# Seven block products in place of eight in the up projections of a mixture of experts, and the first norms moved into attention

### What is the reference?

```python
def expert_step(acc, w):
    wg, wu, wd = w                       # 256x1024, 256x1024, 1024x256, one of 8 experts
    h = jax.nn.silu(x @ wg) * (x @ wu)   # x: 4096 x 256
    return (acc + h @ wd, None)
...
x = L0_attn_x
h = _layernorm(x, axis=-1) * (1 + ca) + sa
x = x + ga * _L0_attn_ref(h, L0_attn_wqkv, L0_attn_wo)
h = _layernorm(x, axis=-1) * (1 + cb) + sb
x = x + gb * _L0_ffn_ref(h, L0_ffn_Wg, L0_ffn_Wu, L0_ffn_Wd)
```

### Which lines change?

In experts 1 to 7, the gate and up projections no longer run chunk by chunk. Two tiles of tokens, two halves of the 256 inputs and two halves of the 1024 columns form a 2x2 by 2x2 block product, done by the scheme of Strassen and Winograd with seven block products. The sums and differences of weight blocks that it wants are made by GpSimd (split_up), those of the tokens once, during expert 0 (turn_tokens). One step q handles four output chunks (two column chunks by two tiles): 14 products of three matmuls and 24 matmuls of the down projection, 66 in all where four chunks had 72. ScalarE copies running sums out of PSUM six times in a step (hold), VectorE adds eight times, multiplies four times and subtracts four times, and ScalarE does four silus and makes the four hi halves. There are 16 steps for each expert. Expert 0 stays as it was. The weight scales are now found in between(q), and the loads use two staging slots in place of three.

The norm of batch 0 alone stays in the first block; batches 1 to 7 are normalised inside attention, one batch ahead, by the next_ functions. The splitting of the attention weights, which GpSimd and ScalarE did, is done by ScalarE and VectorE in two parts. The x1 rows are read back during the last expert and not at the start of the expert block.

```diff
-                    pool.wait_ge(p_alpha_done, 1)
-                    pool.wait_ge(wq_hi_done, 1)
-                    nc.gpsimd.tensor_scalar(wqkv_f[:], wqkv_f[:], alpha[:, 2:3], 1.0, ALU.mult, ALU.mult).then_inc(wq_scaled, 1)
-                    pool.wait_ge(wq_scaled, 1)
-                    nc.gpsimd.tensor_tensor(wqkv_lo.rearrange("p k g n -> p (k g n)"), wqkv_f[:],
-                                            wqkv_hi.rearrange("p k g n -> p (k g n)"), ALU.subtract)
...
-                    for b in range(B):
-                        if b % 4 == 0:
-                            dve.wait_ge(x_in[b // 4], 16 * 4)
-                        for t in range(b * TT, (b + 1) * TT):
-                            nc.vector.bn_stats(stats[:, t, :], x_all[:, t, :]).then_inc(bn_done, 1)
-                    dve.wait_ge(bn_done, B * TT)
-                    for t in range(B * TT):
-                        nc.vector.bn_aggr(mean_var[:, t, :], stats[:, t, :]).then_inc(bn_done, 1)
-                    dve.wait_ge(bn_done, 2 * B * TT)
-                    nc.vector.tensor_scalar(var_eps[:], mean_var[:, :, 1], EPS, None, ALU.add).then_inc(var_done, 1)
+                    dve.wait_ge(x_in, 16)
+                    for t in range(TT):
+                        nc.vector.bn_stats(n_stats[:, t, :], x_first[:, t, :]).then_inc(bn_done, 1)
+                    dve.wait_ge(bn_done, TT)
+                    for t in range(TT):
+                        nc.vector.bn_aggr(n_mean_var[:, t, :], n_stats[:, t, :]).then_inc(bn_done, 1)
+                    dve.wait_ge(bn_done, 2 * TT)
+                    nc.vector.tensor_scalar(n_var[:], n_mean_var[:, :, 1], EPS, None, ALU.add).then_inc(var_done, 1)
...
+                    def next_normalised(n):
+                        act.wait_ge(n_shifted, n)
+                        if n > 1:
+                            act.wait_ge(pair_full, turn(0, HG - 1) + 1 if n == 2 else turn(n - 2, H - HG - 1) + 1)
+                        for tt in range(TT):
+                            last = nc.scalar.activation(xhat[:, tt, :], x_next[:, tt, :], ACT.Identity, scale=n_rstd[:, tt:tt + 1],
+                                                        bias=n_shift[:, tt:tt + 1])
+                        last.then_inc(n_xhat, 1)
...
+                            elif entering(b, h, 0):
+                                turn_next(entering(b, h, 0), turn(b, h))
...
+                    def p1(i, q):
+                        if q == 0:
+                            pe.wait_ge((silu_done, mid_done)[i], PLAIN + 2)
+                        else:
+                            pe.wait_ge(x_held[i], 3 * q)
+                        e, tp, jp = place(q)
+                        if i == 0 and q % TURNS == 0:
+                            pe.wait_ge(w_split, 3 * e + 2)
+                        if i == 0 and e == 1 and jp == 0:
+                            pe.wait_ge(turned, tp + 1)
+                        part(x_bank[i], i, A11, "b11", q, True).then_inc(x_full[i], 1)
...
+                    def p2(i, q):
+                        ready(pe, y_read, 4 * q + i)
+                        part(y_side, i, A12, "b21", q, True).then_inc(y_part, 1)
...
+                    for q in range(NQ):
+                        p1(GATE, q)
+                        p1(UP, q)
+                        p2(GATE, q)
+                        p3(UP, q - 1)
+                        p6(GATE, q)
+                        p6(UP, q)
+                        d("11", q - 1)
+                        p7(GATE, q)
+                        p5(GATE, q)
+                        d("21", q - 1)
+                        p2(UP, q)
+                        p7(UP, q)
+                        d("12", q - 1)
+                        p4(GATE, q)
+                        p3(GATE, q)
+                        d("22", q - 1)
+                        p4(UP, q)
+                        p5(UP, q)
...
+                    for q in range(NQ + 1):
+                        sigmoid("22", q - 1)
+                        sigmoid("21", q - 1)
+                        sigmoid("12", q - 1)
+                        if q < NQ:
+                            hold(1, GATE, q)
+                            hold(1, UP, q)
+                        high("21", q - 1)
+                        if q < NQ:
+                            hold(2, GATE, q)
+                            hold(2, UP, q)
+                        high("12", q - 1)
+                        high("22", q - 1)
+                        if q < NQ:
+                            hold(3, GATE, q)
+                            sigmoid("11", q)
+                            hold(3, UP, q)
+                            high("11", q)
...
+                    def between(q):
+                        e, k = 1 + q // TURNS, q % TURNS
+                        if e + 1 == E:
+                            return
+                        k -= 2 if e == 1 else 0
+                        p = (e + 1) % 2
+                        for i, at in ((0, 1), (1, 3), (2, 9)):
+                            n = 3 * (e + 1) + i
+                            if k == at + 2:
+                                find_bound(dve, n)
+                            if k == at + 3:
+                                guard_bound(dve, n)
+                                find_pow2(dve, p, i, n)
+                            if k == at + 4:
+                                invert_pow2(dve, p, i, n)
+                                scale(e + 1, i)
+                            if k == 13 and i == 2:
+                                derive_first(dve, p, 3 * e + 6)
+                                derive_second(dve, p, e + 1)
+                        for i, at in ((0, 1), (1, 3), (2, 9)):
+                            if k == at:
+                                look(e + 1, i, (0, 1))
+                            if k == at + 1:
+                                look(e + 1, i, (2, 3))
...
+                    def add(c, i, q):
+                        side, full, read, at = read_of(c, i)
+                        dve.wait_ge(full, 4 * q + at + 1)
+                        dve.wait_ge(x_held[i], 3 * q + {"11": 1, "12": 2, "21": 3, "22": 3}[c])
...
+                        nc.vector.tensor_tensor(to, side[:], held_of(c, i), ALU.add).then_inc(read, 1)
+                    def product(c, q):
+                        e, _, _ = place(q)
+                        _, _, read, at = read_of(c, UP)
+                        dve.wait_ge(read, 4 * q + at + 1)
+                        dve.wait_ge(gated_done, 4 * q + GATED_AT[c] + 1)
+                        u = u_sum[(4 * q + SUM_AT.index(c)) % USUMS]
+                        nc.vector.scalar_tensor_tensor(u, u, mid_scale[:, e % 2:e % 2 + 1], g_sum[:, BLOCK[c]],
+                                                       ALU.mult, ALU.mult).then_inc(product_done, 1)
...
+                    for q in range(NQ):
+                        add("11", GATE, q)
+                        between(q)
+                        low("12", q - 1)
+                        low("22", q - 1)
+                        add("11", UP, q)
+                        add("22", GATE, q)
+                        product("11", q)
+                        add("21", GATE, q)
+                        add("12", GATE, q)
+                        low("11", q)
+                        add("21", UP, q)
+                        add("22", UP, q)
+                        collect(q - 1)
+                        product("21", q)
+                        product("22", q)
+                        add("12", UP, q)
+                        low("21", q)
+                        product("12", q)
...
+                    def halve(hi, lo, src):
+                        link(nc.gpsimd.tensor_scalar(hi, src, one[:], 1.0, ALU.mult, ALU.mult))
+                        return nc.gpsimd.tensor_tensor(lo, src, hi, ALU.subtract)
...
+                    def scaled(e, i):
+                        n = 3 * e + i
+                        slot, turn_no = stage_slot(e, i)
                         reduce_amax(pool, n, spare[:])
-                        pool.wait_ge(w_in, 48)
+                        pool.wait_ge(slot_in[slot], 16 * (turn_no + 1))
                         pool.wait_ge(alpha_done, n + 1)
-                        pieces = [slice(at, at + PIECE) for at in range(0, MC, PIECE)]
-                        for piece in pieces:
-                            last = nc.gpsimd.tensor_scalar(w_hi[p][:, i, piece], w_f[:, i, piece], w_alpha[:, i:i + 1], 1.0,
-                                                           ALU.mult, ALU.mult)
-                        last.then_inc(w_hi_done, 1)
-                        pool.wait_ge(w_in, 48)
-                        pool.wait_ge(w_hi_done, n + 1)
-                        for piece in pieces:
-                            last = nc.gpsimd.tensor_scalar(w_f[:, i, piece], w_f[:, i, piece], w_alpha[:, i:i + 1], 1.0,
-                                                           ALU.mult, ALU.mult)
```

(254 more changed lines are left out.)

587 lines of the change are left out of this document (368 added, 219 removed).

### What did one profiled run look like?

How to read it: one execution, slowest core, us unless ns; L and a number is a source line. 1 busy time by engine, 2 the same in 40 slices (tenths; PEclk the granted TensorE clock), 3 DMA queues, 4 the chain that set the end, 5 groups by cost and what they waited for, 6 DMA issues and landing times.

```text
span 3020.5 us, 50514 instructions
## 1 busy us (share of the span) xinstructions
PE 2881.9 (95%) x20115; PEld 1591.2 (53%) x20115; DVE 1874.7 (62%) x3379; ACT 955.8 (32%) x1456; POOL 945.5 (31%) x703
## 2 busy tenths in 40 slices
PE   3799999999998899999999999999999999999999
PEld 2467777777777544444444444444444444444444
DVE  7666666666665766566566556656556655655565
ACT  2465666566566311111111111111111111111112
POOL 3376777677676213011111102201111110210120
PEclk8799999999999999999999999999999999999999
DMA  3333443343344200100100100100010010010002
GB/s 139 91 110 95 113 118 93 100 120 97 94 120 127 105 1 0 43 1 0 42 1 0 42 1 0 40 3 0 0 42 1 0 42 1 0 42 1 0 0 98
DMA packets 93179, 145.07 MB, mean 48 GB/s; under 512 B 6352, under 2 KB 54480, under 8 KB 92880
## 3 DMA queue, kind: packets, MB, share of 16 engines
q1 hardware_dynamic: 93008, 142.64, 15.3%
HBM read 100.67 MB, written 41.94 MB: 47 GB/s over the span
## 4 chain that ended last, share of the span: by engine, by line
PE 66%; DVE 1%; issue 0%; ACT 0%; DVEq 0%; ACTq 0%
PE bank L80 22%; PE bank L82 22%; PE bank L81 22%; DVE mid_hi L1412 0%; DVE x_all L1539 0%; DVE mid L1409 0%; PE bank L1335 0%; DVE mid_lo L1414 0%; ACT L1345 0%; DVEq L1214 0%; PE bank L1283 0%; ACT yT L1399 0%; DVE x_stats L1450 0%; DVE x_t L1446 0%; DVE mean_var L1457 0%
## 5 line engine op out<-in xcount | busy, mean ns | idle before, releaser
L1343 ACT ACTIVATE silu_t<-bank,g_unscale 128x512 f32<-128x512 f32 x512 | 352.1, 688 | 1629.3 <-PE bank L82 1629.3
L1409 DVE SCALAR_TENSOR_TENSOR mid<-bank,mid_scale,silu_t 128x512 f32<-128x512 f32 x512 | 384.2, 750 | 762.4 <-PE bank L82 762.4
L1131 POOL TENSOR_TENSOR p_lo<-p,p_hi 128x1280 f16<-128x1280 f32 x128 | 341.7, 2669 | 200.7 <-ACT p_hi L1033 200.2
L1414 DVE TENSOR_TENSOR mid_lo<-mid,mid_hi 128x512 f16<-128x512 f32 x512 | 384.1, 750 | 17.6
L80 PE MATMUL bank<-hT_hi,w_even 128*128 (+1 forms) x1024 | 388.1, 379 | 2.0 <-ACT silu_t L1347 1.9
L80 PE MATMUL bank<-hT_hi,w_odd 128*128 (+1 forms) x1024 | 388.1, 379 | 0.0
L81 PE MATMUL bank<-hT_lo,w_odd 128*128 (+1 forms) x1024 | 388.1, 379 | 0.0
L82 PE MATMUL bank<-hT_hi,w_odd 128*128 (+1 forms) x1024 | 388.1, 379 | 0.0
L81 PE MATMUL bank<-hT_lo,w_even 128*128 (+1 forms) x1024 | 388.1, 379 | 0.0
L82 PE MATMUL bank<-hT_hi,w_even 128*128 (+1 forms) x1024 | 388.1, 379 | 0.0
L1412 DVE CAST mid_hi<-mid 128x512 f16<-128x512 f32 x512 | 267.4, 522 | 17.6
(11 more groups left out here) (217 smaller groups left out, 5036.6 us busy)
## 6 DMA issues: line engine op xcount, KB each, us to landing
rows<-qk_split SPq DMA_DIRECT2D x64, 512.0 KB, 3.6
w_even<-rows SPq DMA_DIRECT2D x128, 256.0 KB, 4.4
w_even<-rows SPq DMA_DIRECT2D x128, 128.0 KB, 2.6
w_f<-wg SPq DMA_DIRECT2D x10, 1024.0 KB, 5.1
w_f<-wu SPq DMA_DIRECT2D x10, 1024.0 KB, 7.2
w_f<-wd SPq DMA_DIRECT2D x10, 1024.0 KB, 9.6
x_all<-x SPq DMA_DIRECT2D x8, 512.0 KB, 9.0
x_t<-x SPq DMA_DIRECT2D x8, 512.0 KB, 6.0
```

The costliest lines, as they stand in the source:

```text
L1131: nc.gpsimd.tensor_tensor(p_lo[:, h % 2, :], p32[:, h % 2, :], p_hi[:, h % 2, :], ALU.subtract).then_inc(p_lo_done, 1)
L1343: nc.scalar.activation(silu_t[:, j % RING], g_bank[j % 2][:], ACT.Silu, scale=g_unscale[:, p:p + 1]).then_inc(silu_done, 1)
L1409: nc.vector.scalar_tensor_tensor(mid32[:, j % 2], u_bank[j % 2][:], mid_scale[:, p:p + 1], silu_t[:, j % RING], ALU.mult, ALU.mult).then_i ...
L1414: nc.vector.tensor_tensor(mid_lo[:, j % RING], mid32[:, j % 2], mid_hi[:, j % RING], ALU.subtract).then_inc(mlo_done, 1)
```

### How fast was the old version?

| | before |
|---|---|
| time of the profiled execution | 3022.28 us |
| its span | 3020.5 us |
| PE busy | 2881.9 us, 95% |
| DVE busy | 1874.7 us, 62% |
| ACT busy | 955.8 us, 32% |
| POOL busy | 945.5 us, 31% |
| first matmul of the attention block | 87.99 us |
| mean granted clock | 0.988 |

### What was expected?

TensorE was taken to set the time where the change acts most. The terms -145 +45 +168 +18 +8 -41 +20 = +73 us gave about 3095 us, slower, between 3030 and 3150.

### What happened to the run time?

Change in run time: +1.3%.

The changed kernel takes 3063.46 us, the median of its four executions, against 3023.67 us: 40 us, 1.3% slower (ratio 1.0131, 95% interval 1.0111 to 1.0151). One of the four, a slow one of 6667.69 us that nothing here explains, is left out of the ratio; the other three took 3062.5 to 3064.1 us.

The account below looks back on a forecast made before the run.

Parts of the forecast that it names:

- The other way that it named: Experts, step 5: GpSimd reduces in time, so VectorE's wait does not bind; near 2910 us; chance of faster 0.13.
- 672 matmuls fewer are worth 145 us: Seven experts: 16 steps each lose 6 matmuls at 0.216 us on TensorE, minus 145 us.
- The wait idles TensorE for about 28 us: Step 5, six experts: VectorE's find_bound for the up matrix waits about 30 us for GpSimd's reduction; plus 168 us.
- the clock costs 18 us more: Behind each idle stretch of TensorE in six experts: the granted clock will be low, plus 18 us.
- VectorE has hardly any slack: Expert steps: VectorE near 13 of 14.2 us; steps with a collect or GpSimd at work overrun 1 to 2 us; plus 45.
- 8 us for filling the pipeline: Experts: the new pipeline's filling and expert 0 add 8 us.
- The first block ends at about 47 us: Start: one batch to normalise, fewer early loads, no serial GpSimd splitting; attention begins at 47, not 88 us; minus 41.
- The norms cost 20 us inside attention: Attention: the norms come back inside it, where TensorE is nearly full; plus 20 us.

### Why was the prediction right, and which terms were off?

**The main cause.** The kernel became 40 us slower because VectorE, right after handing GpSimd the scale of an expert's gate matrix, waited for a reduction that GpSimd began only after it had split that matrix into its seven blocks: 30.4 us, six times, 182.5 us in all, and TensorE, which needs what VectorE makes, stood idle for 176 us of them. With VectorE's steps for the scale of the up matrix moved from steps 5 to 7 into step 8, and all work kept, the kernel took 2886.0 us in place of 3063.5. So the wait, with the slow clock behind it, cost 177 us, more than the 145 us that the seven-product scheme was to save, and without it the whole change is a gain of 4.5%. Four kernels with 182.5, 56.2, 47.1 and 0 us of this wait took 3063.5, 2941.6, 2940.5 and 2886.0 us: the time goes down with the wait, whether it is the search or the reduction that is moved, though not us for us (the 9 us between the second and the third are worth 1).

The prediction said 3095 us, between 3030 and 3150, slower; it came to 3063, slower. The 1.3% are less than the 2% from which a change counts here as slower, so of the three chances that it gave (0.13 faster, 0.04 the same, 0.83 slower) the smallest came true: its time was nearer than its chances. The other way that it named, a wait in step 5 that doesn't bind, it put at 2910 us; the kernel without the wait took 2886.0, lower by 24 us, the same misses as in the steps below without that of the wait (27 and 5, less 7). Its steps:

- *672 matmuls fewer are worth 145 us.* The count is right, and matmuls still start 0.216 us apart where nothing holds them. Once the wait is gone, the block of experts takes 1888.2 us against 2006.9 before: 118.7 us less, so 145 less a remainder of 26.
- *The wait idles TensorE for about 28 us in each of six experts, 168 us, and the clock costs 18 us more.* Right in place, number and size: TensorE idled 176 us in the trace behind VectorE's halves (27.75 us in the first of the six), and the two together, forecast at 186 us, are 180 us between the blocks of experts with and without the wait, 2068.2 and 1888.2. The 180 are a net: apart from this wait TensorE idled 5.7 us in the steps of the changed kernel and 13.8 in those without the wait, where GpSimd works beside VectorE. So the clock cost about 12 us (an estimate: 180 - 176 + 8), less than the 18.
- *VectorE has hardly any slack, so that steps in which it also adds up the down products (a collect) or in which GpSimd works overrun: 45 us, and 8 us for filling the pipeline.* This was the term that was mis-sized, by 27 us: 26 us are left for it in place of 53, of which 13.8 us are TensorE's idle time over 1600 us of steps; the rest was not taken apart. Why it was too large is read from the traces and not tested. The forecast multiplied mean durations by the number of instructions. But the durations overlap: in the changed kernel a VectorE instruction of 0.68 us starts 0.60 us behind the one ahead of it, and the 0.75 us of the subtraction that makes the lo half, in the kernel before, was itself a mean that held instructions beside GpSimd of up to 1.53 us (0.69 us while GpSimd rests).
- *The first block ends at about 47 us, 41 us earlier.* It ended at 41.7, 46 us earlier.
- *The norms cost 20 us inside attention.* Attention grew by 27, from 925.6 to 952.4 us. With the norms and TensorE's turns for them left out it took 930.4 us, so they cost 22; the other 5 are no more than the same code varies by between kernels (950.4 to 955.4). Over the block TensorE was busy 10.5 us longer than before, of which the 56 transposes of the norms (273 ns of overlapping duration each) can be the whole, and idle 16 us longer: its wait for VectorE to make the lo half of attention's result grew from 11.9 to 33.4 us, and its wait for VectorE to read out that result's rows fell from 27.5 to 21.4.

Summed: -145 + 26 + 180 - 46 + 27 = +42 us, the difference of the spans (41.8). The sum closes of itself, since the 26 are a remainder; the rest is measured. The forecast stood 31 us too high: 27 for the overruns, 6 for the wait, 5 for the start, less 7 for the norms.

Of GpSimd's part of the wait, 8.3 us were the reduction, nearly all of it idle time ahead of an instruction of 0.39 us. Each of the 18 reductions in the steps sits behind such idle time, 6.5 us in the mean and 7.8 us at the most. The Trainium skill (GPSIMD Engine Reference, Instruction dispatch) states that the first call of a freshly loaded kernel pays a code load of about 6 us that no instruction in the profile shows. The trace agrees in size; that the code is loaded anew for every reduction is a reading that no run tests. The Trainium skill (SBUF — State Buffer, SBUF: two separate sides) says that a VectorE instruction with two SBUF inputs and a GpSimd instruction that reads SBUF exclude each other. The traces agree: in the changed kernel the product with the silu and the subtraction for the lo half, both with two inputs in SBUF, went up to 1.76 and 1.75 us beside GpSimd from 0.74 and 0.68, while no add, with one input in PSUM, took more than 0.69 us.

### What carries over to other kernels?

When a helper engine and a busy engine hand small results to and fro, list for each wait what the helper must finish first in its own order; a scale whose matrix is used only by the next expert may still stand as a 30 us wait in the middle of the work that feeds TensorE. Look for the slack in the schedule before trimming work: here an edit that moves a few tiny instructions was worth 177 us, and an eighth of the gate and up projections' matmuls in seven experts 145. An engine that is busy for 84% of a stretch, as VectorE was, need not be the bound, if its own waits still point to the engine that it feeds.

### What did the runs show of the hardware?

Changing to the reduction and back costs GpSimd time on both sides. In the kernel with the reduction ahead of the splitting, GpSimd idles 5.87 us before it and 6.92 us behind it, although it waited for nothing that the profile shows (timeline of GpSimd). The idle time behind it came in all six experts, 42.0 us in all:

```profile
1352.78 0.38 POOL L213 PARTITION_ALL_REDUCE w_amax_all<-w_amax  x1 [5.87 <-issue]
1360.08 1.02 POOL L1915 TENSOR_SCALAR w_even<-w_f,one_e 128x512 f16<-128x512 f32 x1 [6.92 <-issue]
```

Where GpSimd has to wait for a scale behind the reduction anyway, the second idle time does not show.

A short idle time, too, was followed by a slower clock. In the kernel with the search two steps later, VectorE waited for 3.76 us, TensorE was busy for 5.4 of 8 us, and the next 8 us had a mean granted clock of 0.79, so in part 1.2 GHz:

```profile
1376.00:1384.00 8.00, 5.44 (x25) 2.08 (x23) 4.17 (x10) 3.96 (x7) 0.39 (x1) 1.00 0.41 131
1384.00:1392.00 8.00, 7.16 (x26) 2.94 (x27) 5.88 (x11) 3.28 (x5) 0.00 (x0) 0.79 0.01 2
```
